# Gathers and sums of a graph layer paired by two tiles of a block instead of three, with statistics further ahead, narrower first waits, a sixth table buffer and moved ticks

### Which function is being tuned?

```python
# x (6250, 512) f32, 106,250 edges (src, dst) sorted by dst, graph layer 512 -> 512, FFN 512 -> 1408 -> 512
def _L0_gnn_ref(x, src, dst, W_self, b_self, W_neigh, gamma, beta, alpha):
    deg = segment_sum(ones, dst)
    neigh = segment_sum(x[src], dst) / max(deg, 1)
    h = x @ W_self + b_self + neigh @ W_neigh
    h = layernorm(h) * gamma + beta
    h = where(h >= 0, h, alpha * h)
    return h + x

def _L0_ffn_ref(x, w_gate, w_up, w_down):       # weights to -1, 0, 1 times a scale per 128 inputs
    h = silu(x @ q(w_gate).T) * (x @ q(w_up).T)
    return h @ q(w_down).T

x = x + _L0_gnn_ref(_layernorm(x), ...)
x = x + _L0_ffn_ref(_layernorm(x), ...)
```

### Which lines change?

`PER_LOAD` goes from 3 to 2, so that a block's tiles are handed over in nine pairs instead of six triples. In the first pass the statistics of a block are taken up to 14 blocks ahead of the one in work instead of 11; the single-block loads of `x` get 14 semaphores in turn; and the table rows are staged in six buffers, the sixth being the last row of `x1`. In the second pass one held block's product moves to tick 0 of slot 1, the first FFN step in each bank waits only for what used that bank, the last of the first five-plus-two own products may begin from 5.6 on, chunk 9 is placed 1.6 ticks later and the last chunk 3.0 ticks earlier, and behind the last sums (slots 50 on) the norm of a block comes three ticks earlier and VectorE takes its parts two to a tick in slot 50.

```diff
--- before.py
+++ after.py
@@ -21,7 +21,7 @@
 EXPONENT_BITS = 0x7F800000
 TWICE_BIAS_BITS = float(0x7F000000)
 STEPS = 18
-PER_LOAD = 3
+PER_LOAD = 2
 LOADS = STEPS // PER_LOAD
 TICKS = 18
 BIG = float(1 << 17)
@@ -81,8 +81,12 @@
         quarters = [(d + q // KT, q % KT) for q in range(count * KT)]
         ahead = HELD_FIRST * KT if t == 0 else 0
         HELD_AT[t, -1] = quarters[:ahead]
-        for n, quarter in enumerate(quarters[ahead:]):
-            HELD_AT.setdefault((t, 2 + n * 16 // len(quarters[ahead:])), []).append(quarter)
+
+        rest = quarters[ahead:]
+        if t == 1:
+            HELD_AT[t, 0], rest = rest[:KT], rest[KT:]
+        for n, quarter in enumerate(rest):
+            HELD_AT.setdefault((t, 2 + n * 16 // len(rest)), []).append(quarter)
         d += count
 
 
@@ -99,7 +103,9 @@
 
     AT = {}
     PACE, EVEN = 38.0, 35.0
-    pos, own_free, outs_left = 5.12, [0] * (FROM_LANES + XJR), []
+
+    READY_TICKS = {BLOCKS // 5: 20.8, CHUNKS - 1: 16.2}
+    pos, own_free, outs_left = 5.12, [0] * (FROM_LANES + XJR - 1) + [5.6], []
     while sums_left or outs_left or any(in_bank):
         turn += 1
         for bank_of in range(LANES):
@@ -129,7 +135,7 @@
             c, kind, i, w = held_sums
 
             if c and (kind, i, g, w) == ("up", 0, 0, 0):
-                pos = max(pos, FIRST[c] + SIZE[c] + 1 + 19.2 / TICKS, 7.1)
+                pos = max(pos, FIRST[c] + SIZE[c] + 1 + READY_TICKS.get(c, 19.2) / TICKS, 7.1)
             t, k = int(pos), int((pos - int(pos)) * TICKS)
             AT.setdefault((t, k), []).append(len(FSTEPS))
             FSTEPS.append((c, kind, i, g, w, bank_of))
@@ -152,8 +158,13 @@
         c = CHUNK_OF[t - 2]
         ups_of = [[at for at, steps in AT.items() for s in steps if FSTEPS[s][0] == n and FSTEPS[s][1] == "up"] for n in (c - 2, c)]
         assert c < 2 or max(ups_of[0]) < (t, 12), (t, max(ups_of[0]))
-        assert min(ups_of[1]) >= (t + 1, 1), (t, min(ups_of[1]))
+        assert min(ups_of[1]) >= ((t + 1, 1) if t < BLOCKS + 1 else (t, 16)), (t, min(ups_of[1]))
     SLOT_OF = {s: t for (t, k), steps in AT.items() for s in steps}
+
+    def norm_tick(t):
+
+        return 7 if t < BLOCKS + 1 else 4
+
     AGG_AT = [[] for _ in range(TICKS)]
     for j in range(STEPS):
         AGG_AT[2 + j * (TICKS - 2) // STEPS].append(j)
@@ -340,8 +351,8 @@
         WTR = 3
         wtern = hsxflat[:, 4 * D:7 * D].rearrange("p (n g k) -> p n g k", n=WTR, g=KT)
         work16 = work[:, :, :].rearrange("p a b -> p (a b)").bitcast(F16).rearrange("p (a b) -> p a b", b=2 * D)
-        YR = 5
-        ystage = [work16[:, i] for i in range(3)] + [hsxflat[:, i * D:(i + 2) * D] for i in (8, 10)]
+        YR = 6
+        ystage = [work16[:, i] for i in range(3)] + [hsxflat[:, i * D:(i + 2) * D] for i in (8, 10)] + [x1[:, X1R - 1].bitcast(F16)]
         XTR = 6
         xnT_ring = [tile.rearrange("p (k n) -> p k n", k=KT) for i in range(3) for tile in (work[:, 3 + i], rows32[:, 15 + i])]
         held = [x1Tflat.bitcast(F32)[:, i * D:(i + 1) * D].rearrange("p (k n) -> p k n", k=KT) for i in range(HELD_X)]
@@ -377,7 +388,9 @@
 
         LOADED = [(0, 1), (1, 2), (2, 4), (4, 7)] + [(GROUP * g, GROUP * g + GROUP) for g in range(1, GROUPS)]
         STAT = LOADED
-        ld_x = [sem(f"ld_x{g}") for g in range(len(LOADED))]
+        ld_x = [sem(f"ld_x{g}") for g in range(6)]
+        ROWS_R = 14
+        ld_row = [sem(f"ld_row{i}") for i in range(ROWS_R)]
         ld_xlast, ld_dst, ld_pads, ld_const, ld_neigh, ld_self = (
             sem(n) for n in ("ld_xlast", "ld_dst", "ld_pads", "ld_const", "ld_neigh", "ld_self"))
         ld_w = [sem(f"ld_w{q}") for q in range(len(PIECES))]
@@ -457,7 +470,10 @@
             def load_block(b):
 
                 sp.wait_ge(a_xn, b - 3 * GROUP + 1)
-                sp.dma_start(xb(b), x[b * P:(b + 1) * P, :]).then_inc(ld_x[b // GROUP + 3], 16)
+                if b >= 3 * GROUP + ROWS_R:
+
+                    sp.wait_ge(v_stat, (b - ROWS_R) // GROUP + 4)
+                sp.dma_start(xb(b), x[b * P:(b + 1) * P, :]).then_inc(ld_row[(b - 3 * GROUP) % ROWS_R], 16)
 
             by_tile = [w.rearrange("(i p) (g k) -> p i g k", p=P, k=P) for w in (w_gate, w_up, w_down)]
 
@@ -680,7 +696,7 @@
                         for b in ADD_AT.get(s, ()):
                             store_out(b)
                     for part in range(2):
-                        if k == 9 + 2 * part and 0 <= t - 2 < BLOCKS:
+                        if k == norm_tick(t) + 2 + 2 * part and 0 <= t - 2 < BLOCKS:
                             turn_x1(t - 2, part)
                     if k == 12 and t + 2 < BLOCKS:
                         load_edges(t + 2)
@@ -937,8 +953,9 @@
                         pe.wait_ge(a_scaled, NTH[before])
                 elif (c, kind, i, w) not in BEFORE:
 
-                    pe.wait_ge(v_hsd, HELD)
-                    pe.wait_ge(v_h0, EARLY)
+                    pe.wait_ge(v_hsd, HELD if bank_of in (2, 3) else HELD_FIRST)
+                    if bank_of == 0:
+                        pe.wait_ge(v_h0, EARLY - EARLY % 2)
                     if bank_of == LANES - 1:
                         pe.wait_ge(v_own, FROM_LANES)
                 else:
@@ -1123,11 +1140,11 @@
                         step(s)
                     if k == 4 and t < BLOCKS:
                         residual(t)
-                    if k == 7 and 0 <= t - 2 < BLOCKS:
+                    if k == norm_tick(t) and 0 <= t - 2 < BLOCKS:
                         norm_x1(t - 2)
                     if k == 9 and 0 <= t - 1 < BLOCKS:
                         slope(t - 1)
-                    if k == 8 and 0 <= t - 2 < BLOCKS:
+                    if k == norm_tick(t) + 1 and 0 <= t - 2 < BLOCKS:
                         high_x1(t - 2)
 
         @block_ctx.vector
@@ -1302,12 +1319,12 @@
             table_scale()
             done = GROUP
             for i in range(BLOCKS):
-                upto = min(i + 11, GROUP + 2 * (i + 1), BLOCKS)
+                upto = min(i + 14, GROUP + 2 * (i + 1), BLOCKS)
                 for b in range(done, upto):
                     if b == BLOCKS - 1:
                         dve.wait_ge(ld_xlast, 16)
                     elif b >= 3 * GROUP:
-                        dve.wait_ge(ld_x[b // GROUP + 3], 16 * (b % GROUP + 1))
+                        dve.wait_ge(ld_row[(b - 3 * GROUP) % ROWS_R], 16 * ((b - 3 * GROUP) // ROWS_R + 1))
                     elif b % GROUP == 0:
                         dve.wait_ge(ld_x[b // GROUP + 3], 16)
                     block_stats(b)
@@ -1541,11 +1558,13 @@
                         step(s)
                         for b in ADD_AT.get(s, ()):
                             add_out(b)
-                    if k == 10 and 0 <= t - 2 < BLOCKS:
+                    if k == norm_tick(t) + 3 and 0 <= t - 2 < BLOCKS:
                         low_x1(t - 2)
                     if (t, k) in ADD_TICK:
                         add_out(ADD_TICK[t, k])
                     next(part, None)
+                    if t == BLOCKS + 1:
+                        next(part, None)
                     if k == 9 and 0 < t < BLOCKS:
                         degree_ratio(t)
                     if k == 16 and t in NTH_LATER and t < FROM_LANES:
```

### What did one profiled run look like?

One profiled execution on the slowest core, in us unless ns is written; L12 is line 12 of the kernel. 1 busy time (PEld: TensorE's weight loads), 2 busy tenths in 40 slices (PEclk: granted clock), 3 DMA queues, 4 the chain that ended last, 5 costly groups with the idle time before them and its releaser, 6 DMA issues.

```text
span 1718.4 us, 21789 instructions
## 1 busy us (share of the span) xinstructions
PE 1553.1 (90%) x6421; PEld 755.6 (44%) x6422; DVE 1052.6 (61%) x2305; ACT 1180.4 (69%) x2248; POOL 943.3 (55%) x936
## 2 busy tenths in 40 slices
PE   7999989987898899889989988999998997989897
PEld 3444434534444444444444434444444443444343
DVE  8899624545465465664655746557566465474776
ACT  5467500016776787768777886878787885888796
POOL 2123166766667566656666666666666667664000
PEclk9999989999999999999999999999999999999999
DMA  9879389987787777777867868677877777675101
GB/s 297 250 231 283 94 267 310 250 295 206 209 213 207 222 206 214 206 218 198 238 197 215 220 200 235 187 226 209 219 197 225 217 207 219 191 219 143 32 13 42
DMA packets 210883, 353.40 MB, mean 206 GB/s; under 512 B 105482, under 2 KB 105482, under 8 KB 210754
## 3 DMA queue, kind: packets, MB, share of 16 engines
q0 software_dynamic: 70560, 231.27, 47.8%
q1 hardware_dynamic: 140204, 120.73, 24.1%
HBM read 295.79 MB, written 39.62 MB: 195 GB/s over the span
## 4 chain that ended last, share of the span: by engine, by line
PE 70%; issue 8%; ACT 8%; DVE 7%; another core or an unknown queue 5%; SPq 2%; DMA 1%; POOL 0%; DVEq 0%; ACTq 0%; POOLq 0%
PE f_ps L978 19%; PE f_ps L977 19%; PE f_ps L791 12%; PE agg_ps L873 9%; PE agg_ps L875 9%; ACT f_ps L1071 5%; PE side_ps L918 1%; DVE st6p L1146 1%; ACT hT L1096 1%; ACT acc L1081 1%; PE side_ps L787 0%; PE agg_ps L787 0%; DMA rows<-in_x 0%; SPq L600 0%
## 5 line engine op out<-in xcount | busy, mean ns | idle before, releaser
L743 POOL DMA_INDIRECT rows<-node_table,idx x882 | 896.7, 1017 | 474.3 <-issue 251.0
L1071 ACT ACTIVATE f_ps<-f_ps,ratio 128x512 f32<-128x512 f32 (+2 forms) x1303 | 777.4, 662 | 259.8 <-PE f_ps L978 158.9
L977 PE MATMUL f_ps<-x1T,tern 128*128 128x512 f16 (+2 forms) x1144 | 424.6, 374 | 74.5 <-ACT f_ps L1071 37.4
L978 PE MATMUL f_ps<-x1T,tern 128*128 128x512 f16 (+2 forms) x1144 | 422.9, 373 | 0.0
L873 PE MATMUL agg_ps<-rows,hot 128*128 128x512 f16 x846 | 331.9, 392 | 27.3 <-issue 26.3
L875 PE MATMUL agg_ps<-rows,hot 128*128 128x512 f16 x846 | 329.4, 389 | 2.6 <-issue 2.4
L1423 DVE SCALAR_TENSOR_TENSOR acc<-f_ps,scl,acc 128x512 f32<-128x512 f32 (+2 forms) x143 | 102.4, 717 | 239.2 <-PE f_ps L978 121.3
L977 PE MATMUL f_ps<-hT,tern 128*128 128x512 f16 (+2 forms) x572 | 214.7, 378 | 23.5 <-ACT f_ps L1071 17.9
L977 PEld LDWEIGHTS f_ps<-x1T,tern 128*128 128x128 f16 x1144 | 113.4, 99 | 242.4 <-ACT f_ps L1071 76.5
L978 PE MATMUL f_ps<-hT,tern 128*128 128x512 f16 (+2 forms) x572 | 213.6, 376 | 0.0
L873 PEld LDWEIGHTS agg_ps<-rows,hot 128*128 128x128 f16 x846 | 120.1, 142 | 143.1 <-issue 72.8
(11 more groups left out here) (174 smaller groups left out, 1707.9 us busy)
## 6 DMA issues: line engine op xcount, KB each, us to landing
rows<-node_table,idx POOLq DMA_INDIRECT x882
hsx<-own_rows SPq DMA_DIRECT2D x49, 256.0 KB
hsx<-in_x SPq DMA_DIRECT2D x48, 256.0 KB
out_nodes<-work SPq DMA_DIRECT2D x48, 256.0 KB, 2.2
node_table<-work SPq DMA_DIRECT2D x30, 256.0 KB, 4.1
xj<-xnt_rows SPq DMA_DIRECT2D x26, 256.0 KB
acc<-own_rows SPq DMA_DIRECT2D x23, 256.0 KB
own_rows<-acc SPq DMA_DIRECT2D x23, 256.0 KB
```

The lines of the kernel that those rows point to most:

```text
L743: pool.indirect_dma_start(out=rows[:, j, :], out_offset=None, in_=table[:, :], in_offset=bass.IndirectOffsetOnAxis(ap=of[:, j:j + 1], axis ...
L977: pe.matmul(to, lhs, parts[0], start=g == 0, stop=False, skip_group_check=True)
L978: pe.matmul(to, lhs, parts[1], start=False, stop=True, skip_group_check=True).then_inc(p_ff, 1)
L1071: act.activation(ps, ps, ACT.Copy, scale=ratio[:, w if up else 2, j:j + 1]).then_inc(a_scaled, 1)
```

### What were the times without the change?

| | |
|---|---|
| time, median of 3 runs | 1727.25 us (1720.77 to 1727.31) |
| profiled execution, its own time | 1720.83 us |
| its span | 1718.4 us |
| PE busy | 1553.1 us (90%) |
| ACT busy | 1180.4 us (69%) |
| DVE busy | 1052.6 us (61%) |
| POOL busy | 943.3 us (55%) |
| DMA packets | 353.40 MB, mean 206 GB/s |
| chain that ended last | PE 70%, issue 8%, ACT 8%, DVE 7% |

### What happened to the run time?

Change in run time: -1.5%.

The change made the kernel faster: 1700.09 us (median of 10 runs, 1689.2 to 1705.14) against 1725.66 us (10 runs, 1713.54 to 1738.1), a ratio of 0.9854, 95% interval 0.982 to 0.9888. That is 25.6 us between the medians. The profiled execution spans 1700.3 us against 1718.4 us, 18.1 us less, so the traces show some 70% of it and the rest lies in the spread of the executions.

What follows compares the result with a forecast made beforehand. TensorE, busy for 90% of the span in fixed order, was taken to set the time, so only its gaps could go. Terms 5 + 9 + 2 + 3 = 19 us, counted as about 14, took 1727 to 1713 us, range 1700 to 1726.

Steps and rivals of the forecast that it cites:

- First pass, 5 us forecast: First pass: statistics 14 ahead remove most of TensorE's 7.5 us of waits for late group statistics, 5 us.
- The sixth table buffer, nothing forecast: First pass: the sixth table buffer frees ScalarE, not TensorE, and is worth nothing of its own.
- The handover, 9 us forecast: Second pass: pairs return a third to a half of 26.3 us of TensorE waits, taken for unlanded gathers, 9 us.
- what it had expected to stay: Second pass: TensorE's 54.9 us of waits behind ScalarE's scaling stay.
- First waits and the start of the FFN, 2 us forecast: Where the FFN begins, TensorE idle 9.8 of 30 us: waits for each bank's own user may return 2 us.
- The end, 3 us forecast: Behind the last sums, 6.4 us idle in 30: earlier last norm and last chunk return 3 us, less VectorE's own share.
- The 5 us taken off for waits that open elsewhere: Gaps closed in one place partly reopen as waits on scaling, so the 19 us sum counts as about 14.
- The way to the other side, 1735 us: More GpSimd-TensorE handshakes and later chunk 9 raise scaling waits by a third, 18 us: about 8 us slower; slower chance 0.05.

Runs made afterwards that it cites:

- the first pass alone: Kernel before with statistics 14 ahead, the single-block load semaphores this needs and the sixth table buffer, nothing of the second pass: ratio 0.9957.

### Why the prediction came out right, and which of its reasons did not

The prediction was 1713 us in a range of 1700 to 1726 us, faster with a chance of 0.70; the kernel took 1700.09 us. The direction holds, and the range by 0.09 us, which is luck; the gain was 25.6 us where 14 were forecast, and of the reasons given for it one was right, one was right in sign alone and two are not seen in the runs.

**The main cause.** The largest part of the gain comes from handing used tiles back to GpSimd by pairs. With only the unit changed from three tiles to two the kernel took 0.991 of its time (interval 0.9873 to 0.9946), with only the release by pairs 0.9928 (0.9905 to 0.9951), with only the readiness by pairs 1.0014 (0.9986 to 1.0043), and with units of six 1.0581, 101 us more. The earlier statistics of the first pass come second: alone 0.9955, about 7 us. The placements, narrower first waits and earlier norms alone gave 0.9985 with an interval from 0.9959 to 1.0011, nothing that can be measured. The three multiply to 0.985, the measured ratio.

The shares are less sure than that product looks. The whole change with triples put back still took only 0.9895 (0.986 to 0.9931), where the two parts left in it multiply to 0.994. Set against it, the pairs bring 0.996 on top of the rest, with an interval of some 0.991 to 1.001: 7 us there, 15 us by themselves.

**The clock, no term in the sum.** The mean granted clock of the executions was 0.973 in the kernel after and 0.967 in the kernel before, the latter beside the experiments, in other sessions. An estimate from these: span times one less the clock, the most that the lower level can have cost, was 56 us before, 46 us after, 45 us with the whole change but with triples, 52 us with the pairs alone or the release alone and 54 us with the first pass alone. Span times clock, from which that is taken out, was 1661 us before, 1650 after, 1656 for that one with triples, 1649 with pairs alone, 1652 with release alone, 1657 with the first pass alone and 1662 with the placements alone. So of a gain of some 21 us between the mean spans up to 10 us went with a higher clock. With the clock taken out the pairs remain the largest part, 12 us alone and 6 us on top of the rest, and the good time of the whole change with triples is largely clock. What raised the clock, and whether it would again, the runs do not show; single executions of the kernel before spread from 0.958 to 0.975.

**First pass, 5 us forecast.** Right in kind, undersized. The prediction let the late statistics account for TensorE's 7.5 us of waits behind the first one and took off some. Only 1.4 us of them were left, and it missed the clock. In the kernel before, the granted clock of a stretch that follows such waits was below full, as this window shows:

```profile
80.00:120.00 40.00, 36.16 (x102) 17.43 (x101) 38.27 (x81) 23.93 (x82) 7.34 (x7) 0.91 0.76 226
```

and after it was not:

```profile
80.00:120.00 40.00, 39.95 (x124) 19.59 (x123) 38.20 (x84) 30.19 (x104) 8.05 (x7) 1.00 0.70 219
```

The columns are the length, the busy times of PE, PEld, DVE, ACT and POOL, the granted clock, the DMA share and GB/s. TensorE was idle for 3.8 of these 40 us and its clock stood between its two levels of 1.2 and 2.4 GHz on average, at 0.91; with the waits gone it is busy for 39.95 us at 1.00 and issues 124 matmuls instead of 102. A half-clock spell of 6.8 us fell away, worth at most 3.4 us; the other traces with the old statistics have one or two of 3.4 us in the first pass. The Trainium skill, "TensorE: Matmul & The Clock Gate", section "What's actually happening", says that the clock falls to half after idleness; here a 3.8 us wait, the longest but the first, ended at 98.2 us, and the half-clock spell ran from 97.4 to 104.2 us, so the trace agrees. 7.5 - 1.4 + 3.4 = 9.5 us, against 10.0 us seen at the last table row; by the ratio of the statistics and the buffer without the rest, 0.9957 (0.9928 to 0.9985), some 7 us of it reach the end, with an interval of 3 to 12 us.

**The sixth table buffer, nothing forecast.** Right for the time: with it 0.9957, without it 0.9955. The reason given, that it frees ScalarE and not TensorE, was not quite so: in the first pass it moved the last table row from 207.1 to 203.3 us and ended a 2.8 us wait of TensorE, but that was not found again at the end.

**The handover, 9 us forecast: right in sign, wrong in its reason.** The step that failed reads the 26.3 us of waits ahead of a sum as gathers that had not landed. Every wait of that kind over 0.8 us behind the first blocks stood before tile 0 of a block, never before a later unit, and in the kernel before, from the sixth block on, a unit's gathers had landed at least 9.9 us before its use (median 15.7 us, with pairs 17.8 us; from the packets of the transfers). What tile 0 waits for is the bank. One such wait, in the kernel before, in order of time:

```profile
537.51 0.75 DVE L1458 SCALAR_TENSOR_TENSOR work<-agg_ps,inv,hsx 128x512 f32<-128x512 f32 x1
...
538.36 0.62 PE L873 MATMUL agg_ps<-rows,hot 128*128 128x512 f16 x1 [3.43 <-issue]
```

VectorE reads `agg_ps` for the block before until 538.26 us, and TensorE begins the next block's first sum at 538.36 us, idle for 3.4 us. In all eleven traces every such wait from the sixth block on, but for two with the pauses, stood before tile 0 and ended 0.1 us after VectorE's read. They did not shrink with the pairs: 38.2 us after the change, 22.9 us with the pairs alone and 31.5 us with the release alone, against 26.3 us before. And making tiles ready in pairs, the side on which the prediction built half of its term, changed nothing that could be measured (1.0014). What shrank was what it had expected to stay: TensorE's waits behind ScalarE's scaling. With the waits whose releaser the profile does not show counted in, since some of them moved there, they were 76.6 to 86.6 us in the five kernels with triples in full, and 65.8, 70.3 and 71.0 us in the three with release by pairs. All gaps ahead of FFN steps from the sixth block on (from start to start of TensorE's matmuls, less a pitch of 0.22 us, or 0.43 us at half clock; some 23 us of it in every kernel are the longer f32 matmuls of the own products) were 146 to 150 us in those five and 132 to 137 us in those three, while readiness alone had 157 us, the pauses 170 us and sixes 220 us. That is some 12 us, of the size of what the pairs bring.

How a release that comes one tile later holds up the scaling, although the tiles land in good time either way, is not settled. Long unbroken runs of GpSimd's gathers go along with late starts of ScalarE, on 1% of the steps one to three gathers into a run and on 21% eight gathers in. But two pauses of 1.4 us a block in GpSimd's stream, without an earlier release, made the kernel 0.28% slower and not faster, and left the late starts at 205 us against 184 us. Since they also took GpSimd's room away, so that TensorE waited 10.9 us for gathers, they refute the forecast made from the runs and not every form of it. Shown is: the time follows the release, and the loss sits where TensorE and ScalarE hand banks to each other.

**First waits and the start of the FFN, 2 us forecast.** Nothing came: TensorE was idle for 9.6 of 30 us there against 9.8 us, and the placements alone brought the first FFN step 2.9 us later after the first sum, the whole change 2.8 us earlier, within the spread of kernels without them (134.2 to 143.5 us).

**The end, 3 us forecast.** The stretch from the last sum to the end shrank by 1.6 us, and kernels without the new end had as short a one (123.4 us with the statistics alone and 124.0 us with the pairs alone, against 123.8 us), while the whole change with triples, which has it, took 125.6 us. Nothing is shown for it.

**The 5 us taken off for waits that open elsewhere.** The sum of 19 us was already below the 25.6 us measured, so the deduction took it further off. Whether anything was given back is open: the first pass's 10 us came out as 7 us of time, with an interval that holds both, and the waits ahead of a sum grew by 12 us. What kept the sum near the result is that two terms that the runs do not show, 5 us together, stood in for what the two real ones and the clock had more.

**The way to the other side, 1735 us.** It had scaling waits growing by a third through more handshakes. They fell. The 50% more handshakes cost nothing that the runs show. Its sum does not come out either: 18 us less the 14 us forecast leave a slowdown of 4 us, not 8.

### What carries over to other kernels?

Before a wait that the profile puts down to "issue" is given to a suspect, look at which instance of the instruction it stands before: a wait that only ever stands before the first of a group belongs to what frees the bank, not to what fills the operands. In a ring between a slow producer and an in-order consumer, try the unit of release apart from the unit of readiness; here one was worth 0.7% and the other nothing that could be measured. Where a stall ahead of TensorE is removed, look for a half-clock spell behind it as well. When parts of a change are measured one by one, compare their granted clocks too: here the clock carried up to half of the gain and made one partial version look better than the sum of its parts.

### What did the runs show of the hardware that was not expected?

- Handing over by sixes cost 101 us although from the sixth block on the gathered tiles still landed 9.5 us (median) before the use of their unit, at least 2 us; the three waits for gathers that the profile names, 9.1 us, all lie in the first 255 us.
- An indirect gather of 256 KB took 3.8 us (median) from its issue to the end of its last data packet, 5 us at the ninth decile, much the same for each of the units tried (from the packets of the transfers). The Trainium skill, "DMA: Bandwidth & Descriptors", section "Anatomy of one DMA — SWDGE (gpsimd) path", fits 2.0 us + bytes / 436,000 us, by which an estimate is 2.6 us; the measured 3.8 us, at a DMA share of 0.77, is 1.2 us more, and here the measurement decides.
- ScalarE started work up to 7.8 us late (with sixes) while GpSimd issued gathers back to back (1.25 us apart, 0.95 us each), though TensorE's matmuls for it had been issued; the traces don't say through what.
